# Normalized rows behind the attention layer on ScalarE, and the division by the head sums as one product

## The chip, the cores and the metric

The kernel runs on one core of a Trainium2 chip. The metric is the time of one execution on the device, in microseconds (us). The core has five engines that run their own programs and meet only through semaphores: TensorE (PE in the profile; PEld is its weight load), VectorE (DVE), ScalarE (ACT), GpSimd (POOL) and SyncE (SP). Here SP issues most plain DMAs, and POOL issues the indirect ones, which gather or scatter rows by index.

## What is computed

A graph network with 6250 nodes, 106250 edges sorted by receiver, and 128 features. Four layers each end in a layer norm of the sum of the node rows and the layer's output. The change is in the third layer, four attention heads of 32 features:

```python
alpha = exp_e / (denom[:, dst] + 1e-16)          # softmax over the edges of a receiver
weighted = alpha[..., None] * Wh[:, src, :]
out = segment_sum(weighted, dst)                  # per head, then heads side by side: [n, 128]
...
def _layernorm(x, axis=-1, eps=1e-05):
    m = jnp.mean(x, axis=axis, keepdims=True)
    v = jnp.var(x, axis=axis, keepdims=True)
    return (x - m) / jnp.sqrt(v + eps)
x = _layernorm(x + _L2_gnn_ref(...))              # the node stage behind attention does this
x = _layernorm(x + _L3_gnn_ref(...))              # two mean aggregations over x[src] follow
```

## The kernel before

The program is a row of sweeps over the edges, each followed by a node stage; `node_phase(k)` builds the one behind sweep k, and `run` puts a sweep and its node stage into one block, in which every engine runs first its part of the sweep and then its part of the stage. All engines meet at a block's end. The node stage of this case is k = 3, behind the attention sweep. The block behind it starts with the first mean sweep, in which POOL gathers `sender_table` rows for all 106496 edge slots, one indirect DMA for each 128 (L1343); `sender_table` is what the node stage stores.

Nodes lie in tiles of 128 (one node per partition), and tiles in 13 groups: 12 of four tiles (512 nodes) and a last one of a single tile. For k = 3 a group takes these steps; `q, s` in the code is group 2q + s, and s picks one of two buffers.

- POOL gathers, for each tile, the rows of `attention_scan_rows` at the last edge of each node (L768): 128 sums of weighted features and, behind them, four sums of weights. There are 13 buffers for 13 groups, so POOL waits for no reader within the stage.
- DVE, `aggregate`: adds 1e-16 to the head sums, takes the reciprocal and multiplies by the mask of nodes that have edges (L869 to L871, 16 columns for four tiles), then multiplies the features by it, one instruction per tile (L873), into `agg`.
- DVE, `update`: y = x + agg for all tiles (L904), then `bn_stats` and `bn_aggr` per tile (L915, L919), which give mean and variance in `mv`. `y_nm` and `agg` are slots of `recv`.
- ACT, `deviation`: the square root of the variances (L1020).
- DVE, `normalize`: the reciprocal (L927), then (y - mean) * rstd per tile into `x_nm` (L929).
- SP stores the rows into `sender_table` (L801); PE turns them (L1092, four 128x128 transposes) and ACT copies the result from PSUM into `xT` (L1027).

The order on each engine is written out by `straight`: at step i it calls each piece for group i minus the piece's lag. On DVE that is normalize(i-2), update(i-1), aggregate(i); on ACT turned_x(i-3), deviation(i-1); on PE turn_x(i-3). There is no scheduler, and instructions run in the order written. `chain` on DVE makes an instruction add one to a semaphore (`v_done`) and waits for it at once, so that the next one starts only after the end of this one. DVE ends its stage with a wait until all 13 stores have landed.

Of the kernel before, what the change touches and what calls it, by code (L numbers as in the profile page):

```python
# [17 lines left out]
P = 128  # L18
# [3 lines left out]
HEADS = 4  # L22
HID = F // HEADS
EB = 512
CT = EB // P
# [6 lines left out]
NG = -(-N // EB)  # L32
# [4 lines left out]
GROUP_TILES = [min(CT, NR - g * CT) for g in range(NG)]  # L37
# [8 lines left out]
ALU = mybir.AluOpType  # L46
ACT = mybir.ActivationFunctionType
# [39 lines left out]
def gnn_program(nc, a, out):  # L87
    ctx = ExitStack()

    def sb(name, shape, dt=F32):  # L90
        return ctx.enter_context(nc.sbuf_tensor(name, shape, dt))
# [4 lines left out]
    def sem(name):  # L96
        return ctx.enter_context(nc.semaphore(name))
# [4 lines left out]
    with ctx:  # L102
# [22 lines left out]
        x_nm = sb("x_nm", [P, NT, F])  # L125
# [49 lines left out]
        max_carry = sb("max_carry", [HEADS, RT + 1]); sum_carry = sb("sum_carry", [HEADS, RT + 1]); last_c = sb("last_c", [HEADS, 2 * RT])  # L175
        x_new = [sb(f"x_new{s}", [P, CT, F]) for s in range(2)]
        stats = sb("stats", [P, CT, 6]); mv = [sb(f"mv{s}", [P, CT, 2]) for s in range(2)]; std = [sb(f"std{s}", [P, CT]) for s in range(2)]; rstd = sb("rstd", [P, CT])
        head_sum = sb("head_sum", [P, CT * HEADS])
        ones_row = sb("ones_row", [1, P], BF16)
        bank = [ps(f"bank{k}") for k in range(8)]  # L180
        agg, aggT, y_nm, prod = recv[0:2], scan, recv[2:4], [sb(f"prod{s}", [P, EB]) for s in range(2)]
# [4 lines left out]
        v_done = sem("v_done")  # L186
        a_done = sem("a_done")
# [11 lines left out]
        n_rows_free = sem("n_rows_free")  # L199
        n_var = sem("n_var")  # L200
        n_std = sem("n_std")
        n_x = sem("n_x")
        n_x_turned_a = sem("n_x_turned_a")
        n_x_turned_v = sem("n_x_turned_v")
# [6 lines left out]
        n_tab = sem("n_tab")  # L211
# [36 lines left out]
        with ExitStack() as pctx:  # L248
# [33 lines left out]
            tiles = psb("tiles", [P, NT])  # L282
# [431 lines left out]
        def node_phase(k):  # L714
# [3 lines left out]
            norm = k in (1, 2, 3, 5)  # L718
            turn = k in (0, 1, 2, 3)
# [5 lines left out]
            w_tab = {0: w1[:, 0, :], 2: wh[:, :, :].rearrange("p k h -> p (k h)")}.get(k)  # L725
# [7 lines left out]
            late = 3 if dense else 1  # L733
            new = late + norm
# [8 lines left out]
            def tiles(q, s):  # L743
                lo = (2 * q + s) * CT
                return slice(lo, lo + GROUP_TILES[2 * q + s])
# [98 lines left out]
            def vector(v):  # L844
                def chain(ins, n=1):
                    ins.then_inc(v_done, 1)
                    v.wait_ge(v_done, n)
                    v.sem_inc(v_done, -n)
# [4 lines left out]
                def aggregate(q, s):  # L853
                    g = 2 * q + s
                    w = GROUP_TILES[g]
                    if dense:

                        v.wait_ge(n_agg_free, 1)
                        v.sem_inc(n_agg_free, -1)
                    v.wait_ge(node_got[g], 16 * w * (got_before + 1))  # L860
                    tile_mask = mask[:, tiles(q, s)].unsqueeze(2)
                    landed = ring[g % len(ring)]
                    from_rows, o = landed[:, 0:w, 0:F], agg[s][:, 0:w, :]
                    if k == 1:
                        chain(v.tensor_tensor(o, from_rows, b2[:, :].unsqueeze(1).to_broadcast([P, w, F]), ALU.add))
                        chain(v.tensor_tensor(o, o, tile_mask.to_broadcast([P, w, F]), ALU.mult))
                    elif k == 3:
                        h = head_sum[:, 0:w * HEADS].rearrange("p (t h) -> p t h", h=HEADS)
                        chain(v.tensor_scalar(h, landed[:, 0:w, F:F + HEADS], 1e-16, None, ALU.add))  # L869
                        chain(v.reciprocal(h, h))  # L870
                        chain(v.tensor_tensor(h, h, tile_mask.to_broadcast([P, w, HEADS]), ALU.mult))  # L871
                        for c in range(w):
                            ins = v.tensor_tensor(o[:, c, :].rearrange("p (h d) -> p h d", h=HEADS), from_rows[:, c, :].rearrange("p (h d) -> p h d", h=HEADS),  # L873
                                                  h[:, c, :].unsqueeze(2).to_broadcast([P, HEADS, HID]), ALU.mult)
                            ins.then_inc(v_done, 1)
                        v.wait_ge(v_done, w)
                        v.sem_inc(v_done, -w)
                    else:
                        if k in (4, 5):
                            tile_mask = inv_deg[:, tiles(q, s)].unsqueeze(2)  # L880
                        chain(v.tensor_tensor(o, from_rows, tile_mask.to_broadcast([P, w, F]), ALU.mult))
                    if g + len(ring) < NG:
                        v.sem_inc(n_gath_free, 1)
                    if dense:
                        v.sem_inc(n_agg, 1)

                def update(q, s):
                    w = GROUP_TILES[2 * q + s]
                    x, y = x_nm[:, tiles(q, s), :], y_nm[s][:, 0:w, :]
                    if k == 4 and q > 0:  # L890

                        v.wait_ge(n_stored[s], 16)
                        v.sem_inc(n_stored[s], -16)
                    if dense:

                        v.wait_ge(n_rows_ps, 1)
                        v.sem_inc(n_rows_ps, -1)
                    r = tiled(rows_ps[s], w)
                    if k == 1:
                        chain(v.tensor_tensor(y, x, r, ALU.add))  # L900
                    elif k == 2:
                        chain(v.scalar_tensor_tensor(y, x, 2.0, r, ALU.mult, ALU.add))
                    elif k == 3:
                        chain(v.tensor_tensor(y, x, agg[s][:, 0:w, :], ALU.add))  # L904
                    elif k == 4:
                        chain(v.tensor_copy(y, r))
                        v.sem_inc(n_tab, 1)
                    else:
                        chain(v.tensor_tensor(y, x, r, ALU.add))
                    if dense:  # L910
                        v.sem_inc(n_rows_free, 1)
                    if not norm:
                        return
                    for c in range(w):
                        v.bn_stats(stats[:, c, :], y[:, c, :]).then_inc(v_done, 1)  # L915
                    v.wait_ge(v_done, w)
                    v.sem_inc(v_done, -w)
                    for c in range(w):
                        v.bn_aggr(mv[s][:, c, :], stats[:, c, :]).then_inc(n_var, 1)  # L919

                def normalize(q, s):
                    w = GROUP_TILES[2 * q + s]
                    x, y = x_nm[:, tiles(q, s), :], y_nm[s][:, 0:w, :]

                    v.wait_ge(n_std, 1)
                    v.sem_inc(n_std, -1)
                    chain(v.reciprocal(rstd[:, 0:w], std[s][:, 0:w]))  # L927
                    for c in range(w):
                        v.tensor_scalar(x[:, c, :], y[:, c, :], mv[s][:, c, 0:1], rstd[:, c:c + 1], ALU.subtract, ALU.mult).then_inc(v_done, 1)  # L929
                    v.wait_ge(v_done, w)  # L930
                    v.sem_inc(v_done, -w)
                    if turn:
                        v.sem_inc(n_x, 1)
                    if k in (3, 5):
                        v.sem_inc(n_tab, 1)

                def add_c2(q, s):
# [36 lines left out]
                work = [(new + 3, receivers)] * makes_recv + [(new + 3, add_c2)] * (k == 0) + [(late + 1, normalize)] * norm + [(late, update), (0, aggregate)] * gathers  # L974
# [14 lines left out]
            def scalar(act):  # L989
                def chain(ins):  # L990
                    ins.then_inc(a_done, 1)
                    act.wait_ge(a_done, 1)
                    act.sem_inc(a_done, -1)
# [22 lines left out]
                def deviation(q, s):  # L1016
# [2 lines left out]
                    act.sem_inc(n_var, -w)  # L1019
                    act.activation(std[s][:, 0:w], mv[s][:, 0:w, 1], ACT.Sqrt, bias=eps[:, 0:1]).then_inc(n_std, 1)  # L1020

                def turned_x(q, s):
                    n = GROUP_TILES[2 * q + s] * P

                    act.wait_ge(n_x_turned_a, 1)
                    act.sem_inc(n_x_turned_a, -1)
                    chain(act.activation(xT[:, nodes(q, s)], x_ps[:, 0:n], ACT.Copy))  # L1027
                    act.sem_inc(n_x_bank_free, 1)
                    if k == 0:
                        act.sem_inc(n_x_turned_v, 1)  # L1030
                    if by_matmul:
                        act.sem_inc(n_xT_new, 1)

                def table(q, s):
                    w = GROUP_TILES[2 * q + s]
                    if q > 0:
# [7 lines left out]
                    act.sem_inc(n_bank_free[7], 1)  # L1044
                    act.sem_inc(n_heads if k == 2 else n_tab, 1)

                work = ([(new + 2, table)] * (w_tab is not None) + [(new + 1, turned_x)] * turn + [(late, deviation)] * norm
                        + [(1, hidden), (0, keep_aggT)] * dense)
                straight(NG, 2, *work)
                if w_tab is not None:  # L1050
# [901 lines left out]
```

## Time and profile before

| what | value |
|---|---|
| median of 3 runs | 5692.93 us (5690.58 to 5694.49) |
| the profiled execution | 5686.27 us |
| its span from first to last instruction | 5683.4 us |
| mean granted TensorE clock | 0.708 of full |
| POOL busy | 3638.7 us (64%) |
| PE busy | 3105.4 us (55%) |
| DVE busy | 2250.7 us (40%) |
| ACT busy | 1225.5 us (22%) |
| DVE's part of the node stage behind attention, first L869 to end of last L929 | 3366.43 to 3443.23 us |
| first gather of the sweep behind it | 3446.43 us |

Busy shares are means over a program of stages that have different limits. Rows of the timeline give the start and the busy time of instructions in microseconds; "x4" are four merged into one row, and the bracket at the end is the idle time of the engine ahead of the row with what ended it. "DVEq" or "ACTq" there is the engine's own queue, at the line of a wait. A row's time from start to the next start on the same engine holds the instruction and the semaphore work behind it.

### The profile page before, as it was taken

To read this page: it belongs to the slowest core of one execution; us is meant where nothing else is said; L and a number is where in the kernel's file an instruction comes from. 1 tells how busy PE (TensorE), PEld (TensorE's weight loads), DVE (VectorE), ACT (ScalarE), POOL (GpSimd) and SP (SyncE) were. 2 spreads that over 40 slices of the span, in tenths; PEclk is the share of its full clock that TensorE was granted. 3 is DMA by queue.
4 is the path that set the end of the run, shared out by engine and by line. 5 is a ranking of instruction groups with operands and counts; after the bars stand their busy time and mean duration, and the time that the engine had idled before them with its cause. 6 is when DMAs were issued, how large, how long until landed. Compare 5 with 4: busy or idle time off the path is not lost. (4 is left out here: it accounts for less than half of the span.)

```text
span 5683.4 us, 75462 instructions
## 1 busy us (share of the span) xinstructions
PE 3105.4 (55%) x16329; PEld 2308.7 (41%) x16329; DVE 2250.7 (40%) x4032; ACT 1225.5 (22%) x2253; POOL 3638.7 (64%) x3813
## 2 busy tenths in 40 slices
PE   1258888888578885345555543333333533334335
PEld 1244555555366664344444432333333323333333
DVE  2024444444467773455555563222222222222224
ACT  0012222222244442222222221111111211111111
POOL 4067777776701105777777765777777767777776
PEclk7579999999799997677777775555555655555557
DMA  9969999998289994343434333444444334444443
GB/s 252 302 195 299 300 302 302 302 300 286 75 290 327 326 317 104 92 108 106 110 106 109 105 103 109 129 134 129 134 129 134 116 122 134 128 136 127 134 130 103
DMA packets 700220, 1015.33 MB, mean 179 GB/s; under 512 B 150386, under 2 KB 402219, under 8 KB 690059
## 3 DMA queue, kind: packets, MB, share of 16 engines
q1 hardware_dynamic: 378584, 485.42, 25.9%
q0 software_dynamic: 134688, 301.60, 20.4%
q10 hardware_dynamic: 186780, 226.46, 11.6%
q8 instruction: 59, 0.97, 0.1%
q14 instruction: 109, 0.88, 0.1%
HBM read 580.47 MB, written 433.03 MB: 178 GB/s over the span
## 5 line engine op out<-in xcount | busy, mean ns | idle before, releaser
L1343 POOL DMA_INDIRECT gath<-sender_table,src_cols x1664 | 1569.9, 943 | 574.3 <-issue 504.0
L1383 PE MATMUL bank<-ident,gath 128*128 128x128 f32 x1664 | 463.9, 434 | 1278.6 <-DMA gath<-sender_table,src_cols 1278.6
L1616 POOL DMA_INDIRECT gath<-attention_table,src_cols x832 | 808.8, 972 | 262.8 <-issue 190.4
L1140 POOL DMA_INDIRECT gath<-joint_table,src_cols x832 | 789.9, 949 | 258.9 <-issue 189.9
L1383 PEld LDWEIGHTS bank<-ident,gath 128*128 128x128 f32 x1664 | 297.5, 217 | 1444.6 <-DMA gath<-sender_table,src_cols 1444.6
L1409 ACT ACTIVATE rows<-bank 128x512 f32<-128x512 f32 x416 | 248.5, 597 | 1850.6 <-PE bank L1393 1850.5
L768 POOL DMA_INDIRECT gath<-scan_rows,end_i x147 | 140.5, 956 | 569.0 <-ACTq L1543 525.1
L1315 DVE TENSOR_TENSOR_SCAN scan<-meta,scan,bank 128x512 f32<-128x512 bf16 x208 | 266.1, 1279 | 373.3 <-DVEq L1312 360.0
L1426 DVE TENSOR_TENSOR_SCAN scan<-over_head,den,bank 128x512 f32<-128x512 bf16 x104 | 133.1, 1279 | 465.0 <-PE bank L1383 465.0
L1879 DVE TENSOR_TENSOR_SCAN scan<-bank,scan,hid 128x512 f32<-128x512 f32 x208 | 266.2, 1280 | 75.4 <-DVEq L1878 72.1
L1426 DVE TENSOR_TENSOR_SCAN den<-over_head,scan,bank 128x512 f32<-128x512 bf16 x104 | 133.1, 1280 | 411.0 <-PE bank L1383 411.0
L1249 ACT ACTIVATE hid<-bank,b 128x512 f32<-128x512 f32 x208 | 143.0, 688 | 676.4 <-ACTq L1248 621.2
L1301 DVE TENSOR_SCALAR same<-rank,rank_cols 128x128 f32<-128x128 uint8 x832 | 189.2, 306 | 249.4 <-DVEq L1299 228.3
L1208 PEld LDWEIGHTS bank<-same,recv 128*128 128x128 f32 x1664 | 222.2, 208 | 161.8 <-issue 161.8
L1426 DVE TENSOR_TENSOR_SCAN den<-over_head,den,bank 128x512 f32<-128x512 bf16 x104 | 133.1, 1279 | 378.4 <-PE bank L1383 378.4
L1584 DVE TENSOR_TENSOR_SCAN scan<-bank,scan,hid 128x512 f32<-128x512 f32 x208 | 265.8, 1278 | 3.6 <-DVEq L1583 3.3
L1208 PE MATMUL bank<-same,recv 128*128 128x128 f32 x1664 | 266.0, 308 | 0.0
L1426 DVE TENSOR_TENSOR_SCAN scan<-over_head,scan,bank 128x512 f32<-128x512 bf16 x104 | 133.1, 1280 | 307.2 <-PE bank L1383 307.2
L1216 PE MATMUL bank<-hid,w 128*128 128x512 f32 x416 | 248.2, 683 | 1.1 <-PEq L1215 1.1
L1701 PE MATMUL bank<-small,over_head 128*128 128x128 f32 x1664 | 241.4, 293 | 0.0
L1491 PE MATMUL bank<-ident,gath 128*128 128x128 f32 x832 | 233.8, 281 | 8.5
L1206 PE MATMUL bank<-small,w1w 1*128 1x512 f32 x416 | 238.0, 652 | 0.0
(269 smaller groups left out, 5886.0 us busy)
## 6 DMA issues: line engine op xcount, KB each, us to landing
scan_rows<-rows SPq DMA_DIRECT2D x624, 256.0 KB
recv<-receiver_rows SPq DMA_DIRECT2D x416, 256.0 KB
attention_scan_rows<-rows ACTq DMA_DIRECT2D x208, 264.0 KB
receiver_rows<-gath ACTq DMA_DIRECT2D x26, 2048.0 KB, 11.5
factor_rows<-gath ACTq DMA_DIRECT2D x208, 256.0 KB
scan_rows<-rows ACTq DMA_DIRECT2D x208, 256.0 KB
gath<-factor_rows SPq DMA_DIRECT2D x208, 256.0 KB
over_head<-edge_meta SPq DMA_DIRECT2D x52, 1024.0 KB
```

Source lines behind the costliest of these rows:

```text
L1140: pool.indirect_dma_start(out=landed[s][:, c, 0:width], out_offset=None, in_=table[:, :], in_offset=bass.IndirectOffsetOnAxis(ap=src_cols[ ...
L1208: ins = pe.matmul(b[:, c * P:(c + 1) * P], recv[r][:, c, :], same[s % 2][:, c, :], start=False, stop=c == CT - 1)
L1216: pe.matmul(msg_ps[s % 2][:, :], w2[:, :], hid[s % 2][:, :], start=True, stop=True).then_inc(e_msg, 1)
L1315: chain(v.tensor_tensor_scan(scan[s % 2][:, :], go_on, src, scan[1 - s % 2][:, EB - 1:EB], ALU.add if expands else ALU.mult, ALU.max if ex ...
L1343: pool.indirect_dma_start(out=gath[s][:, c, 0:F], out_offset=None, in_=table[:, :], in_offset=bass.IndirectOffsetOnAxis(ap=src_cols[:, t:t ...
L1383: ins = pe.transpose(b[:, c * P:(c + 1) * P], gath[s][:, c, 0:F], ident[:, :])
L1409: act.activation(rows_flat[i % SLOTS][:, :, :], back_ps[i % DEEP][:, :].rearrange("p (c f) -> p c f", f=F), ACT.Copy).then_inc(e_rows, 1)
L1426: v.tensor_tensor_scan(sums[i % DEEP][:, :], go_on, pre_ps[i % DEEP][:, :], sums[(i - 1) % DEEP][:, EB - 1:EB], ALU.mult, ALU.add).then_in ...
L1584: chain(v.tensor_tensor_scan(scan[s % 2][:, :], go_ps[s % 2][:, :], hid[s % 2][:, :], scan[1 - s % 2][:, EB - 1:EB], ALU.mult, ALU.add))
L1616: pool.indirect_dma_start(out=gath[s][:, c, :], out_offset=None, in_=att_d[:, :], in_offset=bass.IndirectOffsetOnAxis(ap=src_cols[:, t:t + ...
L1701: ins = pe.matmul(fac_ps[s % 2][:, c * P:(c + 1) * P], over_head[:, t * P:(t + 1) * P], factor_c[s // SB][:, :], start=True, stop=True)
L1879: chain(v.tensor_tensor_scan(scan[s % 2][:, :], fac_ps[s % 2][:, :], hid[s % 2][:, :], scan[1 - s % 2][:, EB - 1:EB], ALU.mult, ALU.add))
```

## The change

In the node stage behind attention only: `normalize` on DVE makes two small tiles in place of the rows, `scale` = 1/std and `shift` = -mean * scale (four columns each), and gives ACT a semaphore, `n_scale`. A new piece on ACT, `scaled_rows`, then makes the rows as Identity(scale * y + shift), one instruction per tile, and signals PE and SP (`n_x`, `n_tab`), which DVE did before. Since ACT now reads `y_nm`, a second new semaphore, `n_y_free`, makes update(g) wait, for groups 2 to 12, until ACT has read group g-2. And the product with the head sums is one instruction over all tiles of a group.

```diff
-                        for c in range(w):
-                            ins = v.tensor_tensor(o[:, c, :].rearrange("p (h d) -> p h d", h=HEADS), from_rows[:, c, :].rearrange("p (h d) -> p h d", h=HEADS),
-                                                  h[:, c, :].unsqueeze(2).to_broadcast([P, HEADS, HID]), ALU.mult)
-                            ins.then_inc(v_done, 1)
-                        v.wait_ge(v_done, w)
-                        v.sem_inc(v_done, -w)
+                        chain(v.tensor_tensor(o.rearrange("p c (h d) -> p c h d", h=HEADS), from_rows.rearrange("p c (h d) -> p c h d", h=HEADS),
+                                              h.unsqueeze(3).to_broadcast([P, w, HEADS, HID]), ALU.mult))
...
                     elif k == 3:
+                        if q > 0:
+
+                            v.wait_ge(n_y_free, 1)
+                            v.sem_inc(n_y_free, -1)
                         chain(v.tensor_tensor(y, x, agg[s][:, 0:w, :], ALU.add))
...
                     v.wait_ge(n_std, 1)
                     v.sem_inc(n_std, -1)
+                    if k == 3:
+                        chain(v.reciprocal(scale[s][:, 0:w], std[s][:, 0:w]))
+                        v.scalar_tensor_tensor(shift[s][:, 0:w], mv[s][:, 0:w, 0], -1.0, scale[s][:, 0:w], ALU.mult, ALU.mult).then_inc(n_scale, 1)
+                        return
...
-                    if k in (3, 5):
+                    if k == 5:
                         v.sem_inc(n_tab, 1)
...
+                def scaled_rows(q, s):
+                    w = GROUP_TILES[2 * q + s]
+                    x, y = x_nm[:, tiles(q, s), :], y_nm[s][:, 0:w, :]
+
+                    act.wait_ge(n_scale, 1)
+                    act.sem_inc(n_scale, -1)
+                    for c in range(w):
+                        act.activation(x[:, c, :], y[:, c, :], ACT.Identity, bias=shift[s][:, c:c + 1], scale=scale[s][:, c:c + 1]).then_inc(a_done, 1)
+                    act.wait_ge(a_done, w)
+                    act.sem_inc(a_done, -w)
+                    act.sem_inc(n_x, 1)
+                    act.sem_inc(n_tab, 1)
+                    if 2 * q + s + 2 < NG:
+                        act.sem_inc(n_y_free, 1)
...
-                work = ([(new + 2, table)] * (w_tab is not None) + [(new + 1, turned_x)] * turn + [(late, deviation)] * norm
+                work = ([(new + 2, table)] * (w_tab is not None) + [(new + 1, turned_x)] * turn + [(late + 1, scaled_rows)] * (k == 3) + [(late, deviation)] * norm
                         + [(1, hidden), (0, keep_aggT)] * dense)
```

On DVE, in the middle of the stage, from one group's head sums to the next group's `update`, there stands before (`recv0`, `recv1` are the two `agg` buffers, `recv2`, `recv3` the two `y_nm` buffers; the waits are in brackets):

```order
L869 TENSOR_SCALAR head_sum<-gath 128x16 [waits node_got7]
L870 RECIPROCAL head_sum<-head_sum 128x16 [waits v_done]
L871 TENSOR_TENSOR head_sum<-head_sum,mask 128x16 [waits v_done]
L873 TENSOR_TENSOR recv1<-gath,head_sum 128x128 [waits v_done]
L873 TENSOR_TENSOR recv1<-gath,head_sum 128x128 x3
L927 RECIPROCAL rstd<-std0 128x4 [waits v_done,n_std]
L929 TENSOR_SCALAR x_nm<-recv2,mv0,rstd 128x128 [waits v_done]
L929 TENSOR_SCALAR x_nm<-recv2,mv0,rstd 128x128 x3
L904 TENSOR_TENSOR recv3<-x_nm,recv1 128x512 [waits v_done]
```

and now, at the same place:

```order
L871 TENSOR_SCALAR head_sum<-gath 128x16 [waits node_got7]
L872 RECIPROCAL head_sum<-head_sum 128x16 [waits v_done]
L873 TENSOR_TENSOR head_sum<-head_sum,mask 128x16 [waits v_done]
L874 TENSOR_TENSOR recv1<-gath,head_sum 128x512 [waits v_done]
L930 RECIPROCAL scale0<-std0 128x4 [waits v_done,n_std]
L931 SCALAR_TENSOR_TENSOR shift0<-mv0,scale0 128x4 [waits v_done]
L906 TENSOR_TENSOR recv3<-x_nm,recv1 128x512 [waits n_y_free]
```

Eight large instructions have become one large and one small, and the wait ahead of the next `update` is for ACT instead of for DVE's own rows.

On ACT, the last groups of the stage stand before as (groups 11 and 12 use `std1` and `std0`; the last row but one copies group 11's turned rows, the last group 12's):

```order
L1020 ACTIVATE std0<-mv0,eps 128x4 [waits a_done,n_var]
L1027 ACTIVATE xT<-bank6 128x512 [waits n_x_turned_a]
L1020 ACTIVATE std1<-mv1,eps 128x4 [waits a_done,n_var]
L1027 ACTIVATE xT<-bank6 128x512 [waits n_x_turned_a]
L1020 ACTIVATE std0<-mv0,eps 128x1 [waits a_done,n_var]
L1027 ACTIVATE xT<-bank6 128x512 [waits n_x_turned_a]
L1027 ACTIVATE xT<-bank6 128x128 [waits a_done,n_x_turned_a]
```

and now:

```order
L1026 ACTIVATE std1<-mv1,eps 128x4 [waits a_done,n_var]
L1048 ACTIVATE xT<-bank6 128x512 [waits n_x_turned_a]
L1035 ACTIVATE x_nm<-recv3,shift1,scale1 128x128 [waits a_done,n_scale]
L1035 ACTIVATE x_nm<-recv3,shift1,scale1 128x128 x3
L1026 ACTIVATE std0<-mv0,eps 128x1 [waits a_done,n_var]
L1048 ACTIVATE xT<-bank6 128x512 [waits n_x_turned_a]
L1035 ACTIVATE x_nm<-recv2,shift0,scale0 128x128 [waits a_done,n_scale]
L1048 ACTIVATE xT<-bank6 128x128 [waits a_done,n_x_turned_a]
```

The rows of each group stand between the copy of the turned rows of the group before it and the deviation of the group behind it. No load of an activation table is added: one stands ahead of the stage's first deviation, before and now.

## Rows read from the trace of the kernel before

**Rows 1.** The page: busy us of each engine, and the gathers of both mean sweeps.

```profile
PE 3105.4 (55%) x16329; PEld 2308.7 (41%) x16329; DVE 2250.7 (40%) x4032; ACT 1225.5 (22%) x2253; POOL 3638.7 (64%) x3813
...
L1343 POOL DMA_INDIRECT gath<-sender_table,src_cols x1664 | 1569.9, 943 | 574.3 <-issue 504.0
```

**Rows 2.** Busy time by stretch of 20 us inside the node stage; the first row names columns.

```profile
core 0: us, PE busy (x) PEld busy (x) DVE busy (x) ACT busy (x) POOL busy (x), PEclk, DMA share, GB/s
...
3400.00:3420.00 20.00, 3.48 (x14) 2.15 (x12) 15.27 (x73) 2.71 (x8) 0.00 (x0) 0.50 0.19 53
```

**Rows 3.** Timeline of DVE over one group's step: start, busy, instruction, [idle before <- what ended it].

```profile
3380.69 0.69 DVE L904 TENSOR_TENSOR recv<-x_nm,recv 128x512 f32<-128x512 f32 x1 [0.33 <-DVEq L931]
3381.53 0.87 DVE L915 BATCH_NORM_STATS2 stats<-recv 128x6 f32<-128x128 f32 x4
3382.55 0.38 DVE L919 BATCH_NORM_AGGREGATE mv<-stats 128x2 f32<-128x6 f32 x4
3382.84 0.14 DVE L869 TENSOR_SCALAR head_sum<-gath 128x16 f32<-128x16 f32 x1
3383.13 0.25 DVE L870 RECIPROCAL head_sum<-head_sum 128x16 f32<-128x16 f32 x1
3383.53 0.17 DVE L871 TENSOR_TENSOR head_sum<-head_sum,mask 128x16 f32<-128x16 f32 x1
3383.85 0.90 DVE L873 TENSOR_TENSOR recv<-gath,head_sum 128x128 f32<-128x128 f32 x4
3385.01 0.18 DVE L927 RECIPROCAL rstd<-std 128x4 f32<-128x4 f32 x1 [0.26 <-DVEq L926]
3385.34 1.11 DVE L929 TENSOR_SCALAR x_nm<-recv,mv,rstd 128x128 f32<-128x128 f32 x4 [0.15 <-DVEq L848]
3386.78 0.69 DVE L904 TENSOR_TENSOR recv<-x_nm,recv 128x512 f32<-128x512 f32 x1 [0.33 <-DVEq L931]
```

**Rows 4.** Timeline of all engines over the last two groups, to the next sweep.

```profile
3439.17 0.18 DVE L927 RECIPROCAL rstd<-std 128x4 f32<-128x4 f32 x1 [0.26 <-DVEq L926]
...
3441.06 1.09 PE L1092 MATMUL bank<-ident,x_nm 128*128 128x128 f32 x4 [4.31 <-PEq L1090]
...
3441.82 0.18 DVE L919 BATCH_NORM_AGGREGATE mv<-stats 128x2 f32<-128x6 f32 x1
3442.13 0.29 ACT L1020 ACTIVATE std<-mv,eps 128x1 f32<-128x1 f32 x1 [3.44 <-ACTq L1019]
3442.33 0.58 ACT L1027 ACTIVATE xT<-bank 128x512 f32<-128x512 f32 x1
3442.56 0.16 DVE L927 RECIPROCAL rstd<-std 128x1 f32<-128x1 f32 x1 [0.56 <-DVEq L926]
3442.88 0.35 DVE L929 TENSOR_SCALAR x_nm<-recv,mv,rstd 128x128 f32<-128x128 f32 x1 [0.15 <-DVEq L848]
3443.65 0.18 PEld L1092 LDWEIGHTS bank<-ident,x_nm 128*128 128x128 f32 x1 [1.90 <-issue]
3443.68 0.45 PE L1092 MATMUL bank<-ident,x_nm 128*128 128x128 f32 x1 [1.53 <-PEq L1090]
3444.24 0.28 ACT L1027 ACTIVATE xT<-bank 128x128 f32<-128x128 f32 x1 [1.34 <-ACTq L1026]
...
3446.43 0.94 POOL L1343 DMA_INDIRECT gath<-sender_table,src_cols  x1 [53.92 <-POOLq L1889]
```

**Rows 5.** Groups by line and shape: shapes xcount | busy us, mean ns | idle before.

```profile
L1870 DVE TENSOR_TENSOR gath<-gath,small 128x512 f32<-128x512 f32 x208 | 144.4, 695 | 53.8 <-DVEq L1787 53.6 <-DVE small L1800 0.2
...
L1013 ACT ACTIVATE hid<-bank,c 128x128 f32<-128x128 f32 x1 | 0.3, 348 | 0.0
```

**Rows 6.** Timeline of ACT: two activations in a row, in the attention sweep.

```profile
3294.32 0.31 ACT L1737 ACTIVATE small<-small 128x128 f32<-128x128 f32 x1 [5.00 <-ACTq L1736]
3294.53 0.29 ACT L1738 ACTIVATE small<-small 128x128 f32<-128x128 f32 x1
```

**Rows 7.** The stores of the stage, from line L801: duration ns, first and last start.

```profile
L801 SPq DMA_DIRECT2D sender_table<-x_nm x13: 332/359/371, 3374.6 to 3443.6; - x13
```

More of the change, by code:

```diff
@@ L177, in gnn_program @@
         stats = sb("stats", [P, CT, 6]); mv = [sb(f"mv{s}", [P, CT, 2]) for s in range(2)]; std = [sb(f"std{s}", [P, CT]) for s in range(2)]; rstd = sb("rstd", [P, CT])
+        scale = [sb(f"scale{s}", [P, CT]) for s in range(2)]; shift = [sb(f"shift{s}", [P, CT]) for s in range(2)]
         head_sum = sb("head_sum", [P, CT * HEADS])
@@ L201, in gnn_program @@
         n_std = sem("n_std")
+        n_scale = sem("n_scale"); n_y_free = sem("n_y_free")
         n_x = sem("n_x")
```

## The prediction

> **What bounds the kernel now.** I read the page first. POOL is the busiest engine, and the largest of its groups, the gathers of the two mean sweeps, run almost without a gap: of the idle time ahead of them, 504 of 574 us are the engine's own issue time [rows 1]. So the sweep behind our stage is paced by POOL, and what it does follows from when its first gather starts. That gather starts at 3446.43, after POOL has stood still for 53.92 us at the block's end [rows 4]. POOL has done with the node stage's own gathers long before: in the stretch from 3400 to 3420 it has no work at all, while DVE is busy for 15.27 of 20 us, ACT for 2.71 and PE for 3.48 [rows 2]. So in this stage, and up to the next sweep's first gather, one engine sets the time, and it is DVE, although over the whole span DVE is far from the busiest.
>
> Next I read DVE's row of one group. From one `update` (L904) to the next it is 6.09 us, and in it no gap is longer than 0.33 us [rows 3]. The gaps end in DVE's own queue: they are the semaphore work behind a chained instruction, not a wait for another engine. Twelve full groups and a short one, one behind the other, are the stage. ACT, PE and SP follow DVE and wait for it. What is taken out of DVE's row per group comes off the time; what ACT gets is hidden as long as ACT keeps up. At the end of the stage nothing hides anything, so I go through it by itself.
>
> **Part 1: one product in place of four (L873).** From the first L873 to L927 it is 1.16 us: 0.90 for four and 0.26 of semaphore work [rows 3]. The new instruction has 512 columns, two float32 tensors, and one factor spread over 32 columns in four tiles. That is the form of L1870 in the attention sweep, 695 ns [rows 5], and L904, a plain sum of 512 columns, has 0.69 [rows 3]. With the same 0.26 behind it that is 0.955, so 0.205 us less per full group and, for 12 groups, 2.5 us. The short group has one tile and gains nothing. Bounds: nothing gained, if the longer pattern cost as much as the four together; no more than 2.5, since no row of this size is shorter. I take 2.5, for L1870 is the same form on the same engine.
>
> **Part 2: the rows leave DVE (L929).** From L929 to the next L904 it is 1.44 us: 1.11 for four rows and 0.33 of semaphore work (wait and reset, and the two signals to PE and SP) [rows 3]. The reciprocal ahead of it stays. In its place comes `shift`, four columns, not chained, and then the wait for `n_y_free` and its reset. At the top that is a small instruction's 0.17 (L871) and the whole 0.33 behind it, 0.50. At the bottom: an instruction that isn't waited for lets the next one start early; L869 starts 0.29 after the first of four L919, while these are busy for 0.38, so about 0.07 each. A wait and reset more is worth 0.11 (0.26 ahead of L927 against 0.15 ahead of L929) [rows 3]. Together 0.18. I take 0.20, near the bottom, since the instruction is not chained. The gain is 1.24 us per group (0.94 to 1.26). It counts in full for groups 0 to 10, 11 x 1.24 = 13.6 us (10.3 to 13.9); groups 11 and 12 are in part 4.
>
> **Part 3: does ACT keep up?** After parts 1 and 2 DVE's step is 6.09 - 0.205 - 1.24 = 4.64 us. No row shows an activation with two operands per partition and both ends in SBUF. One of 128 columns with one such operand takes 348 ns [rows 5], without it 0.28 (the last L1027) [rows 4], from SBUF to SBUF 0.31 [rows 6]. So 0.28 + 0.07 + 0.07 + 0.03 = 0.45 is my estimate. Two in a row start 0.21 apart where the first is busy for 0.31 [rows 6], so four take 3 x 0.35 + 0.45 = 1.5 us. The bottom is four plain ones (0.9), the top four of 0.45 without overlap (1.8).
>
> The wait for `n_y_free` asks for rows that were made a whole step earlier, so it is met when DVE comes to it. Two loops must fit into 4.64. First: reciprocal to reciprocal through ACT. 0.33 to `shift`, 0.17 for it, 0.13 to ACT (from the end of L919 to L1020), 1.5 for the rows, some 0.3 of semaphore work, 0.29 for the deviation and 0.14 back to DVE [rows 3, 4]: 2.9, or, where the statistics come later than the rows, 0.33 + 0.20 to `update`, 0.84 + 1.02 + 0.38 to the end of `bn_aggr`, and the same 0.13, 0.29 and 0.14 behind: 3.3. Both leave over 1 us. Second: ACT's own order puts a group's rows behind the copy of the turned rows of the group before it, and this copy needs PE: 1.5 for rows, 0.42 from their end to PE (as from the end of the last L929 to its weight load), 1.09 for four transposes, 0.11 back, 0.58 for the copy and about 0.2 of semaphore work [rows 4], in all 3.9. Both fit, so the rows cost nothing within the stage. If the cover were gone, the first 0.7 us more of rows would still be free, and each further 0.1 would cost 0.1 per group.
>
> The Trainium skill speaks against the move: its page "ScalarE: Activation LUTs", section "Rules for kernel authors", gives adding and multiplying to VectorE. The trace bears out the price, 1.11 us for four rows on DVE against my 1.5 on ACT, but not the conclusion, since ACT is idle for most of this stage. The same page, section "What ACT_TABLE_LOAD costs", gives an activation 186 ns and 0.833 ns a column, 93 ns more for each operand per partition, and 93 ns of overlap; by these figures the four rows would take an estimated 1.64 us, and the sum would lose 0.1 us at the end of the stage and nothing else.
>
> **Part 4: the end of the stage.** Counted from the reciprocal of group 11 (L927 at 3439.17). Before, the last L929 ends at 3443.23, after 4.06 us, and the last store is issued at 3443.6 [rows 4, 7]. After: `shift` ends at 0.50, ACT begins the four rows of group 11 at 0.63 and has them at 2.1; PE begins at 2.55 and ends at 3.65; ACT can copy from 3.75 to 4.35 and is free for the next piece at 4.5. The deviation of group 12 fits in between, and its `scale` and `shift` are there by about 3.4, but its single row stands behind the copy in ACT's queue, so it starts at 4.5 and ends at 4.95. That is 0.9 us later than before (0.6 to 1.3 with the bounds of the rows and of the semaphore work). Behind it come the same store, landing and barrier as now.
>
> **The sum** against the profiled execution: 2.5 + 13.6 - 0.9 = 15.2 us less (9.0 to 15.8), 5686.27 - 15.2 = 5671.1. The next sweep's gathers start that much earlier and run at POOL's own pace, so the rest of the program moves with them. The profiled execution lies 6.7 us below the median of the runs, and the runs spread over 3.9 us; I put the gain on the median: 5692.93 - 15.2 = **5677.7 us**.
>
> **Rivals.**
> (a) ACT's loop becomes the bound, but stays under DVE's old step. It needs more than 2.2 us for four rows, 0.55 each without overlap. At 0.65 each, 2.6 us, the loop is 5.0, 0.36 over DVE's step, and 11 groups and the end lose about 5: a gain of 10, 5683. For it: two operands from memory in one activation are not in the trace. Against: one such operand costs 0.07.
> (b) Slower than before: the same loop with rows so dear that it is longer than 6.09 us. The other members are 2.4, so it decides from 3.7 us for four rows, 0.92 each. At 1.2 each the loop is 7.2, 1.1 us over the old step: 11 x 1.1 and some 4 us more at the end, 5709. For it: work moved off a fast engine, in line with the rule named above. Against: no activation of 128 columns takes over 0.35 [rows 5, 6].
> (c) The change does not do what it says for the time: the stage gets shorter, but the first gather doesn't come earlier or the sweep gives it back. About 5693. For it: the barrier ahead of the gather asks for all engines. Against: POOL's 53.92 us of idle time, and the gather comes 2.8 us behind the last store [rows 4, 7], which is what DVE's row ends in.
>
> **How the numbers follow.** Chances: forecast 0.78, (a) 0.08, (b) 0.05, (c) 0.09. The forecast's own range with its bounds and the runs' spread (some 2 us) is 5674 to 5684; it holds (a) too, so about 0.85, and I leave it there. A difference under 0.2%, 11.4 us, can hardly be told from none. The forecast loses a little to that side at its low end, (a) is mostly there, (c) wholly: faster 0.74, within 0.2% 0.21, slower 0.05.
>
> **What would show it.** In the profile of the changed kernel: DVE's step from `update` to `update` near 4.64 us; one product of 0.69 to 0.70; `shift` to `update` 0.2 and the wait for `n_y_free` of no length; rows on ACT near 0.45, starting 0.35 apart; the last row behind the last full copy; the first gather of the mean sweep near 3431. I would be wrong if DVE stood idle ahead of `update` or the reciprocal for ACT, if DVE's instructions grew longer while ACT reads the same rows, or if the gather came no earlier.

## The result

The changed kernel takes 5680.25 us (median of 19 runs), the kernel before, beside it, 5695.47 us. The ratio is 0.9969, with a 95% interval from 0.9963 to 0.9976: 0.31% faster, or 17.7 us (13.7 to 21.1). The two medians themselves lie 15.2 us apart, which is within that interval. The ratio goes by fast runs alone; one run of the kernel before, of 6289.63 us, was slow. The forecast was a gain of 15.2 us and 5677.7 us.

The one profiled execution of the changed kernel is one of the longest of its runs: 5685.26 us, with a span of 5682.8 us against 5683.4 us before. Read by spans, the change would have brought nothing; read by the stage, its effect is plain. I measure the stage from the start of the first head-sum instruction on DVE to the start of the first gather of the next sweep: before, 3366.43 to 3446.43, 80.00 us [rows 4]; after, 3375.90 to 3440.59, 64.69 us. The stage is 15.31 us shorter. In this execution it also began 9.5 us later than in the one before, ahead of anything that the change touches, and behind it each of the two mean sweeps took 2.1 us longer from its first gather to its last (1039.4 and 1039.3 us, where both took 1037.3 before). The same kernel profiled again (below) has 64.64 us for the stage in a span of 5673.4 us. So in these two executions the stage repeats to 0.05 us, while the whole moves by almost ten, and in what follows I go by the stage.

First the page of the changed kernel, busy us of each engine and the gathers, which answer to [rows 1]:

```profile
PE 3113.8 (55%) x16329; PEld 2314.5 (41%) x16329; DVE 2236.8 (39%) x3960; ACT 1247.2 (22%) x2302; POOL 3646.8 (64%) x3813
...
L1364 POOL DMA_INDIRECT gath<-sender_table,src_cols x1664 | 1573.8, 946 | 558.9 <-issue 503.8
```

DVE has lost 14 us of work and ACT has gained 22: more work in all, but less on the engine that the stage waits for. The idle time ahead of the gathers has fallen from 574.3 to 558.9, by 15.4 us, and its issue part has stayed: what went is POOL's wait at the block's end. A single gather takes 946 ns in the mean, where it took 943; that is the longer sweep named above, and the last section comes back to it.

DVE's row over one group's step, which answers to [rows 3] (start, busy, instruction, idle before):

```profile
3396.36 0.69 DVE L906 TENSOR_TENSOR recv<-x_nm,recv 128x512 f32<-128x512 f32 x1
3397.19 0.87 DVE L917 BATCH_NORM_STATS2 stats<-recv 128x6 f32<-128x128 f32 x4
3398.21 0.38 DVE L921 BATCH_NORM_AGGREGATE mv<-stats 128x2 f32<-128x6 f32 x4
3398.51 0.14 DVE L871 TENSOR_SCALAR head_sum<-gath 128x16 f32<-128x16 f32 x1
3398.80 0.25 DVE L872 RECIPROCAL head_sum<-head_sum 128x16 f32<-128x16 f32 x1
3399.20 0.18 DVE L873 TENSOR_TENSOR head_sum<-head_sum,mask 128x16 f32<-128x16 f32 x1
3399.52 0.69 DVE L874 TENSOR_TENSOR recv<-gath,head_sum 128x512 f32<-128x512 f32 x1
3400.47 0.18 DVE L930 RECIPROCAL scale<-std 128x4 f32<-128x4 f32 x1 [0.26 <-DVEq L928]
3400.79 0.16 DVE L931 SCALAR_TENSOR_TENSOR shift<-mv,scale 128x4 f32<-128x4 f32 x1
3400.94 0.69 DVE L906 TENSOR_TENSOR recv<-x_nm,recv 128x512 f32<-128x512 f32 x1
```

The step is 4.58 us, from `update` to `update`; it was 6.09. The reader is to see three things. The product takes 0.69, and 0.95 to the reciprocal, where four took 1.16. From `shift` (L931) to `update` it is 0.15, where the rows took 1.44. And no idle time stands ahead of `update`: the new wait for ACT costs nothing.

ACT beside it, over the same stretch (only ACT's rows):

```profile
3396.49 1.65 ACT L1035 ACTIVATE x_nm<-recv,shift,scale 128x128 f32<-128x128 f32 x4 [0.72 <-ACTq L1033]
3398.71 0.30 ACT L1026 ACTIVATE std<-mv,eps 128x4 f32<-128x4 f32 x1 [0.57 <-DVE mv L921]
3399.76 0.60 ACT L1048 ACTIVATE xT<-bank 128x512 f32<-128x512 f32 x1 [0.75 <-ACTq L1047]
3401.07 1.65 ACT L1035 ACTIVATE x_nm<-recv,shift,scale 128x128 f32<-128x128 f32 x4 [0.72 <-ACTq L1033]
```

The four rows take 1.65 us, and ACT waits three times in each step, the last time 0.72 us for the next `n_scale`. Not all of that is room: in the run with seven activations below, where ACT's rows find their `shift` made, 0.27 us stand between the copy and the rows all the same. So about 0.45 us is the room that ACT's loop still has.

Last, the end of the stage on all engines, which answers to [rows 4]:

```profile
3432.41 0.18 DVE L930 RECIPROCAL scale<-std 128x4 f32<-128x4 f32 x1 [0.26 <-DVEq L928]
...
3433.02 1.65 ACT L1035 ACTIVATE x_nm<-recv,shift,scale 128x128 f32<-128x128 f32 x4 [0.59 <-ACTq L1033]
...
3435.00 0.29 ACT L1026 ACTIVATE std<-mv,eps 128x1 f32<-128x1 f32 x1 [0.34 <-ACTq L1025]
3435.04 0.71 PEld L1113 LDWEIGHTS bank<-ident,x_nm 128*128 128x128 f32 x4 [3.73 <-issue]
3435.07 1.09 PE L1113 MATMUL bank<-ident,x_nm 128*128 128x128 f32 x4 [3.36 <-PEq L1111]
3435.44 0.17 DVE L930 RECIPROCAL scale<-std 128x1 f32<-128x1 f32 x1 [1.49 <-DVEq L928]
3435.75 0.16 DVE L931 SCALAR_TENSOR_TENSOR shift<-mv,scale 128x1 f32<-128x1 f32 x1
3436.28 0.60 ACT L1048 ACTIVATE xT<-bank 128x512 f32<-128x512 f32 x1 [0.99 <-ACTq L1047]
3437.15 0.49 ACT L1035 ACTIVATE x_nm<-recv,shift,scale 128x128 f32<-128x128 f32 x1 [0.27 <-ACTq L1033]
...
3440.59 0.95 POOL L1364 DMA_INDIRECT gath<-sender_table,src_cols  x1 [38.14 <-POOLq L1910]
```

Here ACT is the engine that is waited for. The deviation of group 12 stands behind the four rows of group 11, so DVE is idle for 1.49 us; and the last row, whose `shift` is there at 3435.91, stands behind the copy of group 11 and starts at 3437.15. From the reciprocal of group 11 to the end of the last row it is 5.23 us; it was 4.06.

### The profile page after: what moved, and what is told of

Read it like the earlier page. It is cut to its first block and busy times, and to the rows that moved or that the text cites. A ratio compares the mean times of both kernels' runs of the same rounds, so it can differ in the third digit from the quotient of the medians.

```text
span 5682.8 us, 75474 instructions
## 1 busy us (share of the span) xinstructions
PE 3113.8 (55%) x16329; PEld 2314.5 (41%) x16329; DVE 2236.8 (39%) x3960; ACT 1247.2 (22%) x2302; POOL 3646.8 (64%) x3813
## 5 line engine op out<-in xcount | busy, mean ns | idle before, releaser
L1364 POOL DMA_INDIRECT gath<-sender_table,src_cols x1664 | 1573.8, 946 | 558.9 <-issue 503.8
```

The lines of the kernel that those rows point to most:

```text
L1364: pool.indirect_dma_start(out=gath[s][:, c, 0:F], out_offset=None, in_=table[:, :], in_offset=bass.IndirectOffsetOnAxis(ap=src_cols[:, t:t ...
```

## The experiments

My theory: DVE's row sets the stage, the two parts of the change come off it one for one, ACT's share is free as long as its loop through PE stays under DVE's step, and the end of the stage gives back about a microsecond. The rivals: the parts share a cover; ACT's plain busy time decides, and not the loop; the sweep behind doesn't pay the gain out. A ratio compares a kernel with the kernel before that ran beside it; that kernel's own median was 5694.56 us beside four of the runs (the changed kernel again, the product alone, the rows alone, the last group on DVE) and 5682.81 us beside the other four. The runs with seven activations, with the late copy and with one operand are one execution each and have no ratio; they are read by the stage alone.

**The changed kernel again.**

> The changed kernel once more, beside the three experiments on the same chip. Stage below means: from the start of the first head-sum instruction on VectorE to the start of the first gather of the next sweep; it was 80.00 us before and 64.69 us after. Theory (VectorE's row sets the stage, and the sweep behind it only shifts): the stage is 64.7 again whatever the whole execution takes, and the time is 15 us under the kernel before. Rival (the gain is partly a lucky draw between executions): the stage moves with the whole execution by some us.

Stage 64.64 us. The ratio is 0.9963 (0.9951 to 0.9975), 21 us (14 to 28) less than before. The theory holds: the stage is the same to 0.05 us in an execution whose span is 9.4 us shorter, and in that execution the stage began at 3366.06 instead of 3375.90, so the difference arises ahead of it.

**The product alone.** The kernel before, with

```diff
-                        for c in range(w):
-                            ins = v.tensor_tensor(o[:, c, :]..., from_rows[:, c, :]..., h[:, c, :]...)
...
+                        chain(v.tensor_tensor(o.rearrange("p c (h d) -> p c h d", h=HEADS), from_rows.rearrange(...), h.unsqueeze(3)...))
```

> The kernel before with the one product over four tiles alone; VectorE still makes the normalized rows. Theory (all of VectorE's row is on the path): 12 x 0.205 us less, the stage is 77.5, the time 2.5 us (0.04%) less, which the timing alone can hardly tell. Rival (the shorter product only lets VectorE wait for ScalarE's deviation at the reciprocal): the stage stays at 80.0, and idle time appears ahead of the reciprocal.

Stage 77.78 us, 2.22 less, and the ratio is 0.9990 (0.9981 to 0.9999). Part 1 was 2.5. DVE's rows show the product at 0.69 and 0.95 to the reciprocal, as counted, and a loss elsewhere: one gap of 0.16 us that the kernel before doesn't have, and one of 0.32 for 0.15 ahead of a group's rows (L925). With these 0.33 taken off, part 1 is 2.13. The profile has 2.03 of it up to group 11's reciprocal, and 0.18 behind the last row, which is 3.01 us ahead of the first gather instead of 3.20:

```profile
3392.56 0.69 DVE L872 TENSOR_TENSOR recv<-gath,head_sum 128x512 f32<-128x512 f32 x1
3393.51 0.18 DVE L923 RECIPROCAL rstd<-std 128x4 f32<-128x4 f32 x1 [0.26 <-DVEq L922]
3394.01 1.11 DVE L925 TENSOR_SCALAR x_nm<-recv,mv,rstd 128x128 f32<-128x128 f32 x4 [0.32 <-DVEq L848]
```

No wait for the deviation appears ahead of the reciprocal; the rival falls.

**The rows on ACT alone.** The changed kernel, with

```diff
-                        chain(v.tensor_tensor(o.rearrange("p c (h d) -> p c h d", h=HEADS), from_rows.rearrange(...), h.unsqueeze(3)...))
+                        for c in range(w):
+                            ins = v.tensor_tensor(o[:, c, :]..., from_rows[:, c, :]..., h[:, c, :]...)
...
```

> The changed kernel with the four products per group of the kernel before; ScalarE makes the rows. Theory: the two parts add up, so the stage is 64.7 + 2.5 = 67.2 and the time 12.8 us (0.22%) under the kernel before. Rival (the parts share a cover, ScalarE's loop is near the bound): the stage is 64.7 as with both, the product's gain is hidden.

Stage 66.86 us, 13.14 less than before, and the ratio is 0.9966 (0.9954 to 0.9978). DVE's step is 4.79 us instead of 6.09, except one that is 5.14, with a gap ahead of its `update` that the profile puts down to no wait:

```profile
3385.80 0.69 DVE L910 TENSOR_TENSOR recv<-x_nm,recv 128x512 f32<-128x512 f32 x1 [0.34 <-issue]
```

Up to group 11's reciprocal it is 14.10 us less than before, and from there to the first gather 0.96 more. The parts add up: 2.22 + 13.14 = 15.36, and with both it is 15.31. No cover is shared.

**More work on ACT.** Seven activations per group instead of four.

```diff
-                    for c in range(w):
-                        act.activation(x[:, c, :], y[:, c, :], ACT.Identity, ...).then_inc(a_done, 1)
+                    again = [(x, c) for c in range(w)] + [(x_new[s], c) for c in range(w - 1)]
+                    for o, c in again:
+                        act.activation(o[:, c, :], y[:, c, :], ACT.Identity, ...).then_inc(a_done, 1)
...
```

> The changed kernel, but ScalarE makes three of a full group's four rows a second time, into a spare tile: seven activations per group. The changed trace has four in 1.65 us, each further one 0.39, so seven take 2.82. Theory (ScalarE's loop through TensorE: rows, transposes, copy, next rows; the members beside the rows are 0.37 + 0.03 + 1.09 + 0.12 + 0.60 + 0.27 = 2.48): the loop is 5.30 us, longer than VectorE's step of 4.58; the step becomes 5.3, VectorE waits ahead of the reciprocal, the stage grows by 10 or 11 x 0.72 and 1.2 at the end to about 73.5. Rival (only ScalarE's own busy time counts, 2.82 + 0.60 + 0.30 = 3.7 per group): the step stays at 4.58 and the stage is 65.9.

Stage 73.70 us, and DVE's step is 5.28. The loop had been put at 5.30. One turn of it, on ACT, PE and DVE:

```profile
3394.68 0.60 ACT L1049 ACTIVATE xT<-bank 128x512 f32<-128x512 f32 x1 [0.92 <-ACTq L1048]
...
3395.55 1.65 ACT L1036 ACTIVATE x_nm<-recv,shift,scale 128x128 f32<-128x128 f32 x4 [0.27 <-ACTq L1033]
...
3397.10 1.25 ACT L1036 ACTIVATE x_new<-recv,shift,scale 128x128 f32<-128x128 f32 x3
...
3398.75 0.30 ACT L1026 ACTIVATE std<-mv,eps 128x4 f32<-128x4 f32 x1 [0.40 <-ACTq L1025]
3398.75 1.08 PE L1114 MATMUL bank<-ident,x_nm 128*128 128x128 f32 x4 [4.20 <-PEq L1112]
3399.19 0.18 DVE L930 RECIPROCAL scale<-std 128x4 f32<-128x4 f32 x1 [0.96 <-DVEq L928]
...
3399.96 0.60 ACT L1049 ACTIVATE xT<-bank 128x512 f32<-128x512 f32 x1 [0.91 <-ACTq L1048]
```

Copy, rows, transposes, next copy: from 3394.68 to 3399.96, 5.28 us. ACT still stands idle for 0.92 ahead of the copy, waiting for PE, and DVE for 0.96 ahead of the reciprocal, 0.70 more than its usual 0.26. ACT is not full; a loop of dependences is. The seven rows take 2.80 of the 5.28, 1.15 more than four, and the step grew by 0.70: the other 0.45 was the room.

**The same, with the loop opened.** ACT copies the turned rows one step later.

```diff
-                work = (... + [(new + 1, turned_x)] * turn + [(late + 1, scaled_rows)] * (k == 3) + ...
+                work = (... + [(new + 1 + (k == 3), turned_x)] * turn + [(late + 1, scaled_rows)] * (k == 3) + ...
```

> As the run with seven rows, with ScalarE's copy of the turned rows put one step later, so that the next group's rows no longer stand behind TensorE's transposes of the group just made. Theory (the loop through TensorE is the bound of the run with seven rows): the loop is open, VectorE's step is back at 4.6, and the stage is 64.7 to 66. Rival (ScalarE's queue is simply full with seven rows, whatever their order): the step stays at 5.3 and the stage near 73.5.

Stage 65.35 us, with the same seven activations. The step is back at 4.58, the copy follows the deviation without a wait, and DVE has its 0.26 again:

```profile
3387.65 1.25 ACT L1036 ACTIVATE x_new<-recv,shift,scale 128x128 f32<-128x128 f32 x3
...
3389.30 0.30 ACT L1026 ACTIVATE std<-mv,eps 128x4 f32<-128x4 f32 x1 [0.40 <-ACTq L1025]
3389.51 0.58 ACT L1049 ACTIVATE xT<-bank 128x512 f32<-128x512 f32 x1
3390.08 0.18 DVE L930 RECIPROCAL scale<-std 128x4 f32<-128x4 f32 x1 [0.26 <-DVEq L928]
```

So it is the order, and not the amount of work. Three activations more per group, 15.0 us of work in all, cost 0.7 us here and 9.0 us in the run before it. Of the 0.7, 0.53 stand behind the last row, where it is 3.48 us to the first gather instead of 2.95.

**The price of the second operand.**

```diff
-                        act.activation(x[:, c, :], y[:, c, :], ACT.Identity, bias=shift[s][:, c:c + 1], scale=scale[s][:, c:c + 1]).then_inc(a_done, 1)
+                        act.activation(x[:, c, :], y[:, c, :], ACT.Identity, bias=shift[s][:, c:c + 1]).then_inc(a_done, 1)
```

> The changed kernel with the factor left out: ScalarE makes y + shift, with one operand per partition instead of two, so the rows aren't normalized and its time is read only for the price of the second operand. Theory (each such operand costs alike): a row takes 0.40 us instead of 0.483, four take 1.3 to 1.4, the stage is shorter only at its end, by 0.3 to 0.5, and is 64.3. Rival (the second operand is free, and the row is dear because of its SBUF source and target): 0.48 and 64.7 as before.

The groups of the two kernels by line and shape (xcount | busy us, mean ns | idle before), first of the changed kernel, then of this one:

```profile
L1035 ACT ACTIVATE x_nm<-recv,shift,scale 128x128 f32<-128x128 f32 x49 | 20.3, 483 | 8.5 <-ACTq L1033 8.5
```

```profile
L1035 ACT ACTIVATE x_nm<-recv,shift 128x128 f32<-128x128 f32 x49 | 15.7, 390 | 12.5 <-ACTq L1033 12.5
```

A row takes 390 ns instead of 483, so the second operand costs 93 ns. The stage is 64.31, 0.38 shorter, all of it at the end: ACT has 4.6 us less to do, and within the stage that is worth nothing.

**The last group on DVE.**

```diff
-                    if k == 3:
+                    if k == 3 and 2 * q + s < NG - 1:
                         chain(v.reciprocal(scale[s][:, 0:w], std[s][:, 0:w]))
...
-                    if k == 5:
+                    if k in (3, 5):
                         v.sem_inc(n_tab, 1)
...
+                    if 2 * q + s == NG - 1:
+                        return
...
                     act.wait_ge(n_scale, 1)
```

> The changed kernel, with the last group's single tile of rows made by VectorE as before, so that it stands behind nothing in ScalarE's queue. Theory (the last row waits for ScalarE's copy of the turned rows of the group before): the row ends 0.17 + 0.15 + 0.35 us after its reciprocal begins, about 1.5 us earlier than with the change; the stage is 63.2, the time 1.5 us less than the changed kernel, below what the timing can tell. Rival (the block's end waits for ScalarE's and TensorE's own last work, not for the last store): the stage stays near 64.7.

Stage 63.21 us; the ratio is 0.9954 (0.9941 to 0.9967). The end, on DVE and ACT:

```profile
3419.30 0.18 DVE L930 RECIPROCAL scale<-std 128x4 f32<-128x4 f32 x1 [0.26 <-DVEq L928]
...
3421.89 0.29 ACT L1026 ACTIVATE std<-mv,eps 128x1 f32<-128x1 f32 x1 [0.33 <-ACTq L1025]
...
3422.32 0.16 DVE L933 RECIPROCAL rstd<-std 128x1 f32<-128x1 f32 x1 [1.50 <-DVEq L928]
3422.64 0.34 DVE L935 TENSOR_SCALAR x_nm<-recv,mv,rstd 128x128 f32<-128x128 f32 x1
3423.17 0.60 ACT L1050 ACTIVATE xT<-bank 128x512 f32<-128x512 f32 x1 [0.99 <-ACTq L1049]
```

The last row ends 3.68 us after the reciprocal of group 11, instead of 5.23: it no longer waits for the copy, which only starts at 3423.17. The stage ends earlier with it, so the rival falls. By the stage, 1.48 us better than the change and the best version here; the timing alone can't tell the two apart, their intervals overlap.

**Rows first on ACT.**

```diff
-                work = (... + [(new + 1, turned_x)] * turn + [(late + 1, scaled_rows)] * (k == 3) + ...
+                work = (... + [(late + 1, scaled_rows)] * (k == 3) + [(new + 1, turned_x)] * turn + ...
```

> The changed kernel with ScalarE's order turned: the rows of a group ahead of the copy of the turned rows of the group before it. Theory (the last row loses about 1.1 us behind this copy, and nothing in the middle of the stage depends on the order): the step stays at 4.58, the last row starts 0.13 us after its shift is made, and the stage is 63.6. Rival (the copy, now later, delays the deviation behind it, and VectorE waits at the reciprocal): idle time there in each step and a stage over 64.7.

A miss: stage 64.62 us, no better than 64.69, where 63.6 was expected (the ratio to the kernel before, 0.9969 with 0.9957 to 0.9981, is no different either). The step is 4.58, as in the changed kernel, so neither the theory nor the rival is wrong about the middle of the stage. The end shows what I had left out:

```profile
3411.50 0.18 DVE L930 RECIPROCAL scale<-std 128x4 f32<-128x4 f32 x1 [0.26 <-DVEq L928]
...
3414.09 0.60 ACT L1048 ACTIVATE xT<-bank 128x512 f32<-128x512 f32 x1 [0.33 <-ACTq L1047]
...
3414.95 0.29 ACT L1026 ACTIVATE std<-mv,eps 128x1 f32<-128x1 f32 x1 [0.27 <-ACTq L1025]
3415.39 0.16 DVE L930 RECIPROCAL scale<-std 128x1 f32<-128x1 f32 x1 [2.35 <-DVEq L928]
...
3415.98 0.49 ACT L1035 ACTIVATE x_nm<-recv,shift,scale 128x128 f32<-128x128 f32 x1 [0.73 <-ACTq L1033]
```

The copy of group 10 now stands ahead of group 12's deviation, and the deviation starts 3.45 us after group 11's reciprocal instead of 2.59. The last row does start 0.12 us after its `shift` is made, but the `shift` is 0.86 us later. The queue's order moved the wait from one member of the chain to another. The last row still ends 0.26 us earlier than in the changed kernel (4.97 instead of 5.23 behind the reciprocal), but 0.15 of that is lost again: the first gather starts 3.10 us behind it instead of 2.95. ACT's last copy of turned rows now ends 1.07 us ahead of the first gather, as in the run with the late copy (1.06); in the changed kernel it ends 1.70 ahead. So here the stage seems to wait for that copy and no longer for the last store, which no run tests by itself. With the last group on DVE it is 1.12; if that reading holds, hardly more is to be got there by an earlier last row alone.

## Why the prediction was right, and where not

**What bounds the stage.** Right. The parts come off DVE's row and add up, the first gather comes earlier by what the stage loses, and POOL's wait at the block's end shrinks by it. The prediction put that gather near 3431: it starts at 3430.70 in the second execution, and at 3440.59 in the first, in which the stage began 9.5 us late.

**Part 1, the product.** Right: 0.69 for it, 0.95 to the reciprocal; 2.22 us of 2.5 in the stage, since two gaps on DVE take some of it.

**Part 2, the rows.** The step fell to 4.58, not 4.64. The term behind `shift` was mis-sized: 0.15 measured, 0.20 taken, and the bottom of its range had been 0.18.

**Part 3, ACT's loop.** Right in its conclusion: DVE never waits for ACT in the middle of the stage. The loop was put at 3.9 us, with 0.7 to spare. It is 4.13 by the run with seven activations (2.48 for the members beside the rows, where 2.4 was taken, and 1.65 for four rows), and 0.45 is to spare. The row's price was mis-sized: 0.483 us instead of 0.45, since the second operand costs 0.093 and not 0.07; four take 1.65 instead of 1.5. By the Trainium skill's figures ("ScalarE: Activation LUTs", section "What ACT_TABLE_LOAD costs") a row takes an estimated 0.479 us and four an estimated 1.64, and the trace agrees with them. The rule against such a move that the Trainium skill has on the same page (section "Rules for kernel authors") holds for the work here (20.3 us on ACT for what took 13.8 on DVE), not for the time.

**Part 4, the end.** The mechanism was right, the last row behind the copy; the size was 1.17 instead of 0.9. Of the difference, some 0.12 is there when the copy of group 11 ends, from the dearer rows of group 11; another 0.12 is the time from this copy to the last row (0.27 instead of 0.15), and 0.04 the last row itself. The experiment with the last group on DVE takes this loss away.

**The sum.** Eleven steps at 6.09 - 4.58 = 1.51 and one product at 0.205 are 16.8; the end takes 1.17 of it; two gaps on DVE that the kernel before doesn't have (below), 0.35 over the usual and 0.16, take 0.5; and from the last row's end to the first gather it is 2.95 instead of 3.20. That is 15.4, against 15.31 measured. Of the 0.25 us less behind the last row, 0.07 is the last store, which starts 0.27 us behind the row instead of 0.34; with the product alone, where DVE still makes the last row, it is 3.01, so most of the rest can't be put down to the change. The errors of parts 2 and 4 had opposite signs, and so had the two gaps and the shorter way to the gather, which the prediction didn't have at all: that 15.2 came out so near to 15.31 is partly luck. The time, 5680.25 us instead of 5677.7, is off by 2.6 us because the kernel before is: its median of 19 runs lies 2.5 us over that of the 3 runs from which the forecast set out. The timing gives 17.7 (13.7 to 21.1), and 15.3 lies in it; whether the whole gains a little more than the stage does is not settled.

**The rivals.** (a) and (b) needed more than 2.2 and 3.7 us for four rows; they take 1.65. The run with seven activations is (a) made by force. Of (c), the first half falls with the first gather's start. The second half, that the sweep gives the gain back, falls by the timing, which has at least 13.7 us for the whole, and not by the two profiles of the changed kernel: in both, the mean sweeps take 2 us each longer than before, so the rest of the program did not simply move with the first gather.

## What to carry to other kernels

Where one engine's in-order row sets a stage, count start to start, semaphore work included: what leaves that row is the gain, even if another engine is slower at it. Then close the loops: follow the moved work through the other engine's queue and back, and compare that loop, not the engine's busy share, with the new step; if it is too long, a later place in the queue for one member opens it. And walk the last group by itself, since there every queue position that the middle hides is paid.

## What the runs showed that I had not expected

The time of whole executions varies far more than the stage does. Two executions of the changed kernel differ by 9.4 us in their span, and by 0.05 us in the stage; the difference of 9.84 us is there at the stage's start. The kernel before had medians of 5694.56 and 5682.81 us beside different runs. I didn't look for the cause. The pace of the gathers is a part of the spread among the profiled executions, though not of the difference between these two. The two mean sweeps, from first gather to last, take 1037.3 us each in six of the ten profiled executions (a gather 944 ns in the median) and 1039.2 to 1039.4 in the other four (947 ns). The four are the two of the changed kernel, the one with the last group on DVE and the one with seven activations in the first order; the six are the kernel before and all the others, which have the product, the rows on ACT or both. So neither part of the change brings the longer gather about by itself, nor do both together in the three runs made of it that have the short one; what does, and whether it goes with the program or with the execution, is open. A change of a few microseconds in one stage is better read from that stage's two ends than from the time.

DVE shows two gaps that no dependence of the kernel explains, in every execution in which they occur at one and the same instruction: 0.16 us between the second and third `bn_aggr` of the stage's first group, and 0.50 instead of 0.15 ahead of group 11's first `bn_stats`. In the changed kernel, and in the runs made of it with the last group on DVE, seven activations (both orders), one operand and the rows first, both are there; with four products, whose DVE program is longer, neither is, but the one of 0.34 shown there; the kernel before has neither; with the product alone the first is there, and the 0.17 more ahead of the rows. That speaks for the place in the program and against the work, but it is not shown. In the changed kernel's rows they stand like this:

```profile
3380.04 0.25 DVE L921 BATCH_NORM_AGGREGATE mv<-stats 128x2 f32<-128x6 f32 x2 [0.16 <-issue]
...
3429.63 0.88 DVE L917 BATCH_NORM_STATS2 stats<-recv 128x6 f32<-128x128 f32 x4 [0.50 <-DVEq L850]
```

What the engine waits for there, the profiles don't show, and I did not try it.
